# Radial features of layer 3 computed inside layer 2's edge loop, and an earlier place for the turned logits

**Trace summary.** One profiled execution on the slowest core, in us unless ns is written; L12 is line 12 of the kernel. 1 busy time (PEld: TensorE's weight loads), 2 busy tenths in 40 slices (PEclk: granted clock), 3 DMA queues, 4 the chain that ended last, 5 costly groups with the idle time before them and its releaser, 6 DMA issues. The chain is left out here.

```text
span 8929.5 us, 158572 instructions
## 1 busy us (share of the span) xinstructions
PE 7045.3 (79%) x41668; PEld 5973.5 (67%) x41668; DVE 5955.9 (67%) x24801; ACT 4550.2 (51%) x14545; POOL 5509.9 (62%) x6658
## 2 busy tenths in 40 slices
PE   0303888888889889999989997788777777777777
PEld 0203777777777776777767776688666666666765
DVE  4403777777788875555666665566688888888873
ACT  0002666666666654555556665588644444444432
POOL 6877888888865535777567774244455555555540
PEclk9999999999999987999999997555588888888885
DMA  5332333333322211222222221122222222222220
GB/s 212 77 64 51 55 53 54 53 53 54 53 45 41 41 26 44 55 55 55 38 55 60 60 60 32 42 49 49 53 48 49 49 49 49 48 49 49 49 35 10
DMA packets 685141, 473.97 MB, mean 53 GB/s; under 512 B 312707, under 2 KB 641592, under 8 KB 684003
## 3 DMA queue, kind: packets, MB, share of 16 engines
q0 software_dynamic: 256000, 249.17, 15.5%
q1 hardware_dynamic: 418178, 188.98, 9.1%
q10 hardware_dynamic: 10078, 25.68, 0.8%
HBM read 364.19 MB, written 97.24 MB: 52 GB/s over the span
## 5 line engine op out<-in xcount | busy, mean ns | idle before, releaser
L1269 POOL DMA_INDIRECT l_edges_message<-target_table,l_edges_rows x880 | 1411.4, 1604 | 268.0 <-issue 267.7
L816 PE MATMUL l_edges_sums<-l_edges_prod,l_edges_hot 128*125 128x192 f32 (+1 forms) x7040 | 1172.8, 320 | 8.0 <-DVE l_edges_prod L875 7.7
L1516 ACT ACTIVATE l_edges_logits_turned<-l_edges_head_logits 12x256 bf16<-12x256 f32 (+1 forms) x440 | 164.2, 373 | 1830.6 <-PE l_edges_head_logits L1371 1830.6
L816 PEld LDWEIGHTS l_edges_sums<-l_edges_prod,l_edges_hot 128*125 128x125 f32 x7040 | 1087.9, 188 | 10.1 <-issue 9.6
L1259 POOL DMA_INDIRECT l_edges_message<-message_table,l_edges_rows x880 | 873.7, 993 | 349.0 <-issue 331.7
L729 POOL DMA_INDIRECT l_edges_message<-message_table,l_edges_rows x880 | 870.4, 989 | 253.3 <-issue 214.6
L1536 ACT ACTIVATE l_edges_vectors_by_y<-l_edges_message,l_edges_rows 128x96 f32<-128x96 f32 x2640 | 742.7, 360 | 462.1 <-DMA l_edges_message<-target_table,l_edges_rows 462.1
L778 ACT ACTIVATE l_edges_hot<-l_edges_hot,l_edges_rows 128x125 f32<-128x125 f32 x3080 | 936.8, 390 | 4.9 <-POOL l_edges_hot L741 4.9
L1358 PE MATMUL l_edges_dense<-l_edges_dense_v,l_edges_tensor_turned 128*128 128x128 f32 x5280 | 923.4, 321 | 0.0
L1358 PEld LDWEIGHTS l_edges_dense<-l_edges_dense_v,l_edges_tensor_turned 128*128 128x128 f32 x5280 | 837.2, 229 | 64.3 <-issue 61.7
L1334 PE MATMUL l_edges_turned<-k_consts,l_edges_tensor_product 128*128 128x128 f32 x5280 | 731.9, 284 | 110.9 <-ACT l_edges_tensor_turned L1486 95.0
(11 more groups left out here) (370 smaller groups left out, 18113.0 us busy)
## 6 DMA issues: line engine op xcount, KB each, us to landing
l_edges_rows<-rows_by_dst SPq DMA_DIRECT2D x660, 90.0 KB, 2.2
l_edges_message<-message_table,l_edges_rows POOLq DMA_INDIRECT x1760, 2.6
rows_by_dst<-front_pad_d SPq DMA_DIRECT2D x20, 990.0 KB, 17.8
l_radial_rows<-rows_by_dst SPq DMA_DIRECT2D x220, 90.0 KB
place_row_buffer<-in_edge_rows_dram SPq DMA_DIRECT2D x50, 328.1 KB
rows_by_src<-front_pad_s ACTq DMA_DIRECT2D x20, 759.0 KB, 12.5
l_edges_rows<-rows_by_src SPq DMA_DIRECT2D x220, 69.0 KB
l_edges_message<-target_table,l_edges_rows POOLq DMA_INDIRECT x880, 3.7
```

The costliest lines, as they stand in the source:

```text
L816: last = pe.matmul(out[0:PB, bank, col:col + n], hot[b][:, u, y, :], m, start=u == 0, stop=u == 1, skip_group_check=True)
L1269: pool.indirect_dma_start(out=msg[s][:, u, :], out_offset=None, in_=k.table_dst, in_offset=bass.IndirectOffsetOnAxis(ap=rows[s][:, u, R_DS ...
```

**Timings so far.**

| stretch | what runs | us for one group | TensorE busy, granted clock |
|---|---|---|---|
| 1500 to 2500 us | layer 0, attention, with GpSimd placing rows | 1000 / 86 = 11.6 | 8 to 9 tenths of each slice, 9 tenths or more |
| 4700 to 5300 us | layer 2's edge loop | 600 / 138 = 4.35 | 100%, 1.00 |
| 5800 to 6300 us | the radial stage | 500 / 152 = 3.29 | 89%, 0.50 |
| 7000 to 8000 us | layer 3, attention | 1000 / 98 = 10.2 | 79%, 0.83 |

**Task.**

```python
x = x + _L2_gnn_ref(relu(_layernorm(x)), ...)      # layer 2: gather, per-edge weights, segment sum
x = x + _L3_gnn_ref(relu(_layernorm(x)), ...)      # layer 3: attention
# inside layer 3
h = jax.nn.silu(_ln(edge_scalars @ rw1 + rb1, rg1, rbe1))
h = jax.nn.silu(_ln(h @ rw2 + rb2, rg2, rbe2))
w = h @ rw3 + roff
...                                                # messages from w, the node tables and edge_vec
a = jnp.einsum('ehk,hk->eh', _smooth_leaky(alpha), alpha_dot)
amax = jax.lax.stop_gradient(jax.ops.segment_max(a, edge_dst, num_segments=n))
a = jnp.exp(a - amax[edge_dst])
a = a / (jax.ops.segment_sum(a, edge_dst, num_segments=n)[edge_dst] + 1e-12)
ns = jax.ops.segment_sum(vs * a[..., None], edge_dst, num_segments=n).reshape(n, H * H0)
nv = jax.ops.segment_sum(vv * a[..., None, None], edge_dst, num_segments=n).reshape(n, H * H1, 3)
```

**Change tried.** Layer 2's loop carries the radial stages (class `Radial`, lags 1 to 11); the separate stage, its row loads and its own turning of the features are gone. To make room in PSUM the sums of layer 2 have one pair of banks in place of two, the radial products of both layers share one bank, and so do the two flips; VectorE adds the sums first in its iteration. In `attention_edges` (layers 0 and 3) TensorE turns the logits ahead of the values, weights and dense products instead of after `fetch`, the turned logits have two buffers, and the wait for ScalarE's reading of that bank moves from `argue` on VectorE to `fetch` on TensorE. In layer 3 `turn_first` goes ahead of `front`.

The class `Radial` holds the bodies of the removed `radial_hidden`; shown are what differs from it (the buffers, `bank`, the waits), and then the diff of the loops.

```diff
+class Radial:
+
+
+    MUL, VAR, NORM, FLIP, SILU, OUT = (1, 6), (2, 7), (3, 8), (4, 9), (5, 10), 11
+
+    def __init__(self, k, feat):
+        self.k, self.feat = k, feat
...
+        self.p_mul = k.ps("radial_product", [128, 2, 256])
+        self.p_flip = k.ps("radial_flipped", [128, 2, GE])
...
+    def beside(self, n, g):
+
+        return min(g + 5, NG - 1) if n else g - 5
+
+    def bank(self, pe, emptied, n, g, each):
+
+        if past(g, 1):
+            pe.wait_ge(emptied[n], g * each)
+        if n == 0 and g > 5:
+            pe.wait_ge(emptied[1], (g - 5) * each)
+
+    def store(self, sp, at):
+        g, s, r = at
+        sp.wait_ge(self.silued[1], g + 1)
+        sp.dma_start(self.k.hidden[ds(g * 64, 64), :], self.hid[1][s][0:64, :]).then_inc(self.out_done[s], 16)
+
+    def stored(self, sp):
+        for s in range(RING):
+            sp.wait_ge(self.out_done[s], NG // RING * 16)
+
+    def power(self, pool, n, at):
+        g, s, r = at
+        pool.wait_ge(self.vard[n], 2 * g + 2)
+        v = self.var[n][s % 2][:]
+        pool.tensor_tensor(v, v, self.k.half[:, 0:2], ALU.pow).then_inc(self.powed[n], 1)
+
+    def multiply(self, pe, n, at):
+        g, s, r = at
+        if n == 0:
+            src = self.feat[s % 2]
+        else:
+            pe.wait_ge(self.silued[0], g + 1)
+            src = self.hid[0][s]
+        self.bank(pe, self.cent, n, g, 1)
...
+    def flip(self, pe, n, at):
+        g, s, r = at
+        pe.wait_ge(self.normed[n], g + 1)
+        self.bank(pe, self.affined, n, g, 2)
+        for u in range(2):
+            last = pe.transpose(self.p_flip[0:64, n, u * 128:u * 128 + 128], self.cen[n][s][:, u, :],
+                                self.k.const("ident"))
+        last.then_inc(self.flipped[n], 1)
+
+    def affine(self, act, n, at):
+        g, s, r = at
+        b = s % 2
+        for m, count in ((n, g + 1), (1 - n, self.beside(n, g) + 1)):
+            if count > 0:
+                act.wait_ge(self.flipped[m], count)
+        if past(g, 2):
+            act.wait_ge(self.silued[n], g - 1)
+        src = self.p_flip[0:64, n, :]
...
+    def centre(self, act, n, at):
+        g, s, r = at
+        for m, count in ((n, g + 1), (1 - n, self.beside(n, g) + 1)):
+            if count > 0:
+                act.wait_ge(self.mul[m], count)
+        if past(g, RING):
+            act.wait_ge(self.flipped[n], g - RING + 1)
+        act.activation(self.cen[n][s][:], self.p_mul[:, n, 0:128].rearrange("p (u f) -> p u f", u=2),
+                       ACT.Copy).then_inc(self.cent[n], 1)
...
-def late_edges(k, tag, rows_dram, width, block_of, gather_col, local_col, y_cols, silu, acc):
...
+def late_edges(k, tag, rows_dram, width, block_of, gather_col, local_col, y_cols, silu, acc, beside=False):
...
-        feat = [k.sb(f"features{s}", [64, GE]) for s in range(2)]
+        feat = [k.sb(f"features{s}", [65 if beside else 64, GE]) for s in range(2)]
         hid = [k.sb(f"hidden{s}", [64, GE]) for s in range(2)]
         tanh = [k.sb(f"tanh{s}", [64, GE]) for s in range(2)]
         p1 = [k.ps(f"turned{s}", [128, 2, GE]) for s in range(2)]
         pw = [k.ps(f"weights{s}", [128, 2, 256]) for s in range(2)]
-        pa = [k.ps(f"sums{s}", [128, 2, 512]) for s in range(2)]
+        NP = 1 if beside else 2
+        pa = [k.ps(f"sums{s}", [128, 2, 512]) for s in range(NP)]
+        radial = Radial(k, feat) if beside else None
+
+        def radials(eng, j, c, *stages):
+            for stage, lags in stages:
+                for n in range(2):
+                    at = group(j, c, lags[n])
+                    if at and beside:
+                        stage(eng, n, at)
         row_in = [k.sem(f"row_in{s}") for s in range(RING)]
         gathered = [k.sem(f"gathered{s}") for s in range(RING)]
         (cleared, hots, turned, copied, hidden, silued, weighed, multiplied, summed, added,
@@ -707,14 +864,22 @@
         @block.sync
         def _(sp):
             def body(j, c):
-                g, s, r = group(j, c, 0)
+                at = group(j, c, Radial.OUT)
+                if at and beside:
+                    radial.store(sp, at)
+                at = group(j, c, 0)
+                if not at:
+                    return
+                g, s, r = at
                 if past(g, RING):
                     sp.wait_ge(hots, g - RING + 1)
                     sp.wait_ge(turned, g - RING + 1)
                     sp.wait_ge(gathered[s], r * 32)
                 sp.dma_start(rows[s][:], view[ds(g, 1)].rearrange("a p u w -> p (a u) w"))\
                     .then_inc(row_in[s], 16)
-            steps(sp, body, 0)
+            steps(sp, body, Radial.OUT if beside else 0)
...
+                if beside:
+                    radials(pool, j, c, (radial.power, Radial.VAR))
+            steps(pool, body, Radial.VAR[1] if beside else 1)
 
         @block.scalar
         def _(act):
@@ -753,7 +920,9 @@
                     act.wait_ge(turned, g + 1)
                     if past(g, 2):
                         act.wait_ge(hidden, g - 1)
-                    act.activation(feat[s % 2][:], p1[s % 2][0:64, 0, :], ACT.Copy).then_inc(copied, 1)
+                        if beside:
+                            act.wait_ge(radial.mul[0], g - 1)
+                    act.activation(feat[s % 2][0:64, :], p1[s % 2][0:64, 0, :], ACT.Copy).then_inc(copied, 1)
                 at = group(j, c, 1)
                 if at:
                     g, s, r = at
@@ -768,6 +937,9 @@
                             act.wait_ge(weighed, g - 1)
                         act.activation(hid[s % 2][:], p1[s % 2][0:64, 1, :], ACT.Relu)\
                             .then_inc(silued, 1)
+                if beside:
+                    radials(act, j, c, (radial.centre, Radial.MUL))
+                    radials(act, j, c, (radial.affine, Radial.FLIP))
                 at = group(j, c, 2)
                 if at:
                     g, s, r = at
@@ -778,7 +950,9 @@
                             last = act.activation(hot[s % 2][:, u, y + 4 - n_y, :], one_hot, ACT.Identity,
                                                   scale=rows[s][:, u, lo_y + y:lo_y + y + 1])
                     last.then_inc(hots, 1)
-            steps(act, body, 3)
+            if beside:
+                act.wait_ge(radial.ones, radial.n_ones)
+            steps(act, body, Radial.FLIP[1] if beside else 3)
 
         @block.tensor
         def _(pe):
@@ -795,17 +969,22 @@
                         last = pe.transpose(p1[s % 2][0:64, 0, u * 128:u * 128 + 128],
                                             rows[s][:, u, R_A64:R_A64 + 64], k.const("ident"))
                     last.then_inc(turned, 1)
+                if beside:
+                    radials(pe, j, c, (radial.multiply, Radial.MUL))
+                    radials(pe, j, c, (radial.flip, Radial.FLIP))
                 at = group(j, c, 3)
                 if at:
                     g, s, r = at
                     b = s % 2
                     pe.wait_ge(hots, g + 1)
                     pe.wait_ge(multiplied, g * 5 + 5)
-                    if past(g, 2):
+                    if past(g, NP) and not beside:
                         pe.wait_ge(added, g * 2 - 2)
-                    out = pa[b]
+                    out = pa[b % NP]
 
                     for y, bank, col in ((0, 0, 0), (1, 0, 160), (2, 1, 0), (3, 1, 192)):
+                        if past(g, 1) and beside and col == 0:
+                            pe.wait_ge(added, g * 2 - 1 + bank)
                         for u in range(2):
                             if y == 0:
                                 n, m = 160, prod[b][:, u, 0:160]
@@ -820,7 +999,7 @@
                 if at:
                     g, s, r = at
                     pe.wait_ge(copied, g + 1)
-                    pe.matmul(p1[s % 2][0:64, 1, :], fc1, feat[s % 2][:], start=True, stop=True)\
+                    pe.matmul(p1[s % 2][0:64, 1, :], fc1, feat[s % 2][0:64, :], start=True, stop=True)\
                         .then_inc(hidden, 1)
                 at = group(j, c, 1)
                 if at:
@@ -832,14 +1011,34 @@
                         last = pe.matmul(pw[s % 2][:, u, 0:WN], hid[s % 2][:, u * 128:u * 128 + 128], fc2,
                                          start=True, stop=True)
                     last.then_inc(weighed, 1)
-            steps(pe, body, 4)
+            if beside:
+                pe.wait_ge(radial.ones, radial.n_ones)
+            steps(pe, body, Radial.FLIP[1] if beside else 4)
 
         @block.vector
         def _(dve):
             dve.memset(acc[:], 0.0).then_inc(cleared, 1)
             dve.wait_ge(cleared, 1)
 
+            if beside:
+                radial.setup(dve)
+
+            def add(j, c):
+                at = group(j, c, 4)
+                if at:
+                    g, s, r = at
+                    b = s % 2
+                    blk = dve.value_load(block_of[0:1, ds(g, 1)], min_val=0, max_val=NB - 1)
```

(53 more changed lines are left out.)

252 lines of the change are left out of this document (64 added, 188 removed).

**Outcome.** Change in run time: -0.47%.

The changed kernel takes 8887.7 us (median of 10 runs, 8868.8 to 8957.2), the one before in the same comparison 8937.0 us (10 runs, 8932.2 to 8943.4). The ratio is 0.9953, with a 95% interval of 0.9932 to 0.9973: faster by 0.5%, 49 us, where 552 us were forecast. The profiled execution took 8881.9 us, its span is 8880.1 us.

The account below looks back on a forecast made before the run. It took layer 2 as bound by TensorE, the radial stage as at half clock, layer 3 as bound by a ring through all engines; 315 + 30 + 190 + 20 = 555 us less gave 8380, predicted 8385 us, 8250 to 8580.

Parts of the forecast that it names:

- the four terms: Whole kernel: 315 us merged loop, 30 start and drain, 190 layer 3, 20 layer 0; sum 555 us less.
- The merged loop: Layer 2's loop with radial work: 6.2 us a group, 1.44 under the 7.64 of both, times 220 groups: 315 us less.
- a stage's start and drain: Separate radial stage merged into layer 2's loop: its start and drain go, 30 us less.
- the risk: Merged loop: stalls on the single pair of sum banks and shared banks, TensorE at half clock, about 9 us a group.
- Layer 3: Layer 3's loop: turned logits and copy leave the ring, 0.7 us a group, 150 us; with clock 40 us, 190 less.
- the clock: Layer 3's loop: shorter TensorE gaps may lift the clock, now 0.83, for 40 us more.
- Layer 0: Layer 0's loop: nothing while GpSimd places rows and paces it, 20 us less in the last 70 groups.
- the slower case: Merged loop stalls at half clock, early turn holds TensorE in layer 0 for GpSimd: about 9080 us; chance of slower 0.03.

**Why the prediction was wrong.**

Forecast were 8385 us, 552 less; measured 8887.7, 49 less. The direction was right, and none of the four terms was: the small gain is what the merged loop's 105 us leave when layer 0 has taken 56 of them.

**The merged loop: forecast 345 us less (315 in the loop, 30 for a stage's start and drain), measured 105. This is the main cause.** The step that failed is the price of a group of layer 2's loop with the radial work in it: 6.2 us, from 5.55 us of TensorE's work at full clock and 0.65 us for stalls. Measured are 7.14 us, against 4.33 and 3.29 us for the two separate loops before. The single pair of sum banks and the shared radial banks, which I named as the risk, held nothing up. The cause is the order on SyncE: the load of the next group's rows stands behind a store of radial features that waits for VectorE's last radial product, so the loads no longer run ahead: they are issued 1 us before TensorE has finished with the group and take 2.1 us, and a ring closes from TensorE's radial flips through ScalarE, VectorE, SyncE and the load back to TensorE. With those two issues swapped and nothing else, the kernel took 8551.7 us, 336 us less, the loop 5.62 us a group, TensorE 100% busy, and the clock rose from 0.88 to 1.00. Of the 1.52 us a group between the two, TensorE stood idle for 0.65, and 0.87 were the same work at the lower mean clock. The sum of TensorE's work, 5.55 us, was thus right within 0.07 us at full clock; what was missing is that the removed stage issued its row load ahead of its store and the new loop does not. The new order stood in the diff.

**Layer 3: forecast 190 us less, measured 0.** I took the turned logits and their copy, which VectorE waited for ahead of the exponent's argument (91.0 us in 1000), for time that the loop would get back: 0.7 us a group, 150 us. They did leave that wait, whose releaser is now the fetch, and 81.9 us of it stayed. The loop takes 2227.3 to 2227.7 us in all six kernels in which TensorE's waits for other engines in that loop were not or only partly filled, old order and new; and with these gaps filled by matmuls whose output nobody reads, at full clock, the old order runs at 9.60 us a group and the new at 9.52. The move was worth about 0.08 us, not 0.7. That other waits close the ring once the clock is full is the likely reason, not a shown one; VectorE is then busy for 870 us in 1000. What costs time in layer 3 is the half clock that follows some of TensorE's gaps: with the gaps filled the loop fell by 143 us in the new order (clock 0.83 to 1.00) and by 129 us in the old one. I had priced the clock at 40 us, with the remark that shorter gaps may lift it. Splitting one gap of 2.0 us into three did not lift it: with the old order nearly half of the groups take 10.1 us, most others less, and one in seven 11.3 us or more; with the new order they alternate between 10.95 and 9.53 us, with the same mean.

**Layer 0: forecast 20 us less, measured 56 more.** I expected nothing while GpSimd places rows and sets the pace, and 20 us less in the last 70 groups. Those last groups lost 5 us, the first 150 lost 45. TensorE takes its work in order, and the wait for GpSimd's parts now stands ahead of the values, weights and dense products, from which the next logits come; GpSimd in turn began to wait for those logits, 27.6 us in 1000. With the old order put back in layer 0 alone the kernel took 8830.1 us, 58 us less. With the new order and the gap filled by idle matmuls, the clock was again that of before (0.95) and 38 of the 56 us stayed. This points to the longer ring as the larger part and the clock as the smaller, but the end of layer 0 in this order differs by 64 us between traces of the same code, so the shares are not shown. The forecast named this way, but only as part of the slower case.

**A stage's start and drain: forecast 30 us, measured about nothing.** From layer 2's last addition to layer 3's first the kernel takes 726 us less. By the stage's 3.29 us a group its 220 groups alone are 724 of them, and layer 2's loop now starts 5 us later behind layer 1. The 105 us are thus all from the loop: 0.48 us a group.

Open is why the loop of layer 3 comes out at the same 2227.5 us in the kernel before, in the changed one and with three extra matmuls in the old order, although their single groups differ, 9.5 to 11.7 us. The granted clock and the loop's pace seem to lock: in the changed kernel the clock falls once in every two groups, 20.5 us apart. That a faster group meets the next fall of the clock sooner is argued, and no run here isolates it.

**What to carry to other kernels.**

When a stage is merged into another loop, follow each engine's queue, those that only issue DMA too: a load that must run ahead has to stand in front of whatever waits for the end of the iteration. Swapping two issues was worth 336 us here, seven times what the change itself had gained. A wait seen just ahead of an instruction is not what the loop gains when it goes; look for the next wait on the ring, and whether TensorE's gaps let its clock fall, and try filling a gap with idle matmuls as a test of what the clock costs. Ahead of moving work up in an in-order queue, ask whose result the moved piece waits for and what now stands behind it.

**What the runs showed of the hardware.**

Three versions of layer 3's loop whose gap stayed open, in six kernels, take 2227.3 to 2227.7 us, with mean clocks of 0.83 and 0.90 and single groups mostly from 9.5 to 11.7 us; two with the gap filled take 2084.2 and 2098.5. In the old order three extra matmuls a group were worth nothing (8926.6 us against 8931.5 before), five were worth 129 us (8803.3 against 8932.5): the gain came all at once, when the clock stopped falling.

TensorE's clock fell to half in layer 3 although it never stood still for long: between 7000 and 8000 us its gap in a group of 10.2 us was mostly 2.0 us before the change and never above 2.9, and after it no single gap was above 1.8 us. The clocks do not go by the idle time in all: with three extra matmuls in the old order TensorE was idle for 124 us in that stretch and the clock was 0.90, and with three in the new order it was idle for 153 us at 1.00.

The kernel before scatters by 11 us over its 10 runs, the changed one by 88 us over 10. Two stretches move from trace to trace with the same code: layer 0's loop in the new order ended at 3352.6, 3353.4, 3335.5 (with two extra matmuls) and 3417.0 us, in the old order at 3295.8 to 3299.2; and the merged loop with the load behind the store took 1541.9 to 1573.9 us in four traces. Both run at mean clocks from 0.85 to 0.95. Layer 3's loop, at 0.83, does not move at all, so a clock that falls does not by itself make a loop scatter.
